# Differences to source rows and columns moved from VectorE to GpSimd and ScalarE, in a deformable convolution followed by a spectral convolution

### What does this kernel compute?

```python
om = _grouped_conv(x, offset_w, offset_b, DG)              # 54 maps: offsets and mask
mask = sigmoid(om[:, 36:]).reshape(B, DG, 9, 64, 64) * 2.0
py = off[:, :, :, 0] + (ky * 2 + grid_y)
px = off[:, :, :, 1] + (kx * 2 + grid_x)
val = _bilinear_gather(xg, py, px) * mask                  # four corners, weights (1-w), w
out = einsum('bgckhw,ogck->bohw', val, w)
x = x + out                                                # x inside is group-normalized
...
x = x + spectral_conv(group_norm(x))                       # layer 1: rfft2, mix, irfft2
```

### What was edited?

The add and the limiting go to GpSimd, the absolute value to ScalarE; VectorE keeps the row hats and the products. The new parts stand in each engine's program as follows.

```diff
@@ gpsimd
+            def distances(n, c):
+                at = PRIME + NCH * n + c
+                d = near[c % 2]
+                pool.wait_ge(s_cp, at + 1)
+                if c > 0:
+                    pool.wait_ge(s_out[2], PRIME + TILES * n + c)
+                elif not (isinstance(n, int) and n == 0):
+                    pool.wait_ge(s_out[2], PRIME + TILES * n - 1)
+                pool.sem_inc(s_pass_pool, 1)
+                pool.tensor_tensor(d[:], omt[:, c].rearrange("p k a u -> p (k a u)")[:, 0:144, None].to_broadcast([128, 144, WIN]), base[:], ALU.add).then_inc(s_near, 1)
+                pool.wait_ge(s_abs, at + 1)
+                pool.sem_inc(s_pass_pool, 1)
+                pool.tensor_scalar(d[:], d[:], 1.0, -1.0, ALU.min, ALU.add).then_inc(s_min, 1)
+
             def step(b, t, main, prep, ahead):
+                if main and t <= 5:
+                    distances(b, t + 2)
                 if t == 0 and prep:
...
                     pool.tensor_copy(xn[:].rearrange("p (e r k) -> p e r k", r=4, k=W // 4),
                                      xpad[:, 2 + 8 * c:10 + 8 * c, 2:2 + W].rearrange("p e (k r) -> p e r k", r=4)).then_inc(s_xn, 1)
+                if prep and t >= 7:
+                    distances(b + 1, t - 7)
@@ scalar
+            def distances(n, c):
+                act.wait_ge(s_near, PRIME + NCH * n + c + 1)
+                act.activation(near[c % 2][:], near[c % 2][:], ACT.Abs).then_inc(s_abs, 1)
...
                 if main:
                     upper_values(b, t)
+                if main and t <= 5:
+                    distances(b, t + 2)
                 if prep and 1 <= t <= 6:
                     normalize(b + 1, t + 1)
...
                 elif prep and t >= 1:
                     maps_sorted(b + 1, t - 1)
+                if prep and t >= 7:
+                    distances(b + 1, t - 7)
@@ vector, hats
-                maps = omt[:, c].rearrange("p k a u -> p (k a u)")
-                dve.wait_ge(s_cp, at + 1)
                 d = near[c % 2]
-                dve.tensor_tensor(d[:], maps[:, 0:144, None].to_broadcast([128, 144, WIN]), base[:], ALU.add).then_inc(s_near, 1)
-                dve.wait_ge(s_near, at + 1)
-                dve.scalar_tensor_tensor(d[:], d[:], -1.0, d[:], ALU.mult, ALU.max).then_inc(s_abs, 1)
-                dve.wait_ge(s_abs, at + 1)
-                dve.tensor_scalar(d[:], d[:], 1.0, -1.0, ALU.min, ALU.add).then_inc(s_min, 1)
                 dve.wait_ge(s_min, at + 1)
                 dve.wait_ge(s_sig, at + 1)
```

More of the change, by code:

```diff
@@ L374, in hats @@
                 at = PRIME + NCH * n + c
-                maps = omt[:, c].rearrange("p k a u -> p (k a u)")
-                dve.wait_ge(s_cp, at + 1)
                 d = near[c % 2]
-                dve.tensor_tensor(d[:], maps[:, 0:144, None].to_broadcast([128, 144, WIN]), base[:], ALU.add).then_inc(s_near, 1)
-                dve.wait_ge(s_near, at + 1)
-                dve.scalar_tensor_tensor(d[:], d[:], -1.0, d[:], ALU.mult, ALU.max).then_inc(s_abs, 1)
-                dve.wait_ge(s_abs, at + 1)
-                dve.tensor_scalar(d[:], d[:], 1.0, -1.0, ALU.min, ALU.add).then_inc(s_min, 1)
                 dve.wait_ge(s_min, at + 1)
                 dve.wait_ge(s_sig, at + 1)
-                dve.scalar_tensor_tensor(rowh[c % 2][:], d[:, 0:72, :], 2.0, maps[:, 144:216, None].to_broadcast([128, 72, WIN]),
+                dve.scalar_tensor_tensor(rowh[c % 2][:], d[:, 0:72, :], 2.0, omt[:, c].rearrange("p k a u -> p (k a u)")[:, 144:216, None].to_broadcast([128, 72, WIN]),
                                          ALU.mult, ALU.mult).then_inc(s_hat, 1)
```

### What did one profiled run look like?

The page is one execution under the profiler, slowest core; times in us unless marked ns, Lnnn a source line. Parts: engine busy times, 40 slices in busy tenths (PEclk is TensorE's granted clock), DMA queues, the critical chain, the costliest instruction groups (busy, mean ns, idle before and its releaser), DMA issues. The chain is left out here.

```text
span 2597.3 us, 67581 instructions
## 1 busy us (share of the span) xinstructions
PE 2138.8 (82%) x27397; PEld 1713.7 (66%) x27397; DVE 1333.6 (51%) x1954; ACT 838.2 (32%) x1572; POOL 99.2 (4%) x90
## 2 busy tenths in 40 slices
PE   5799999999999999999999979975455545555598
PEld 4677677777777677776777759974444444444598
DVE  2765765765765656657656827862222222222255
ACT  2444444444444444444444424430000000000243
POOL 3000000000000000000000000000000000000000
PEclk9999999999999999999999989997868686777899
DMA  3334334233234334333333323219999999999686
GB/s 103 102 87 118 86 88 118 76 87 111 74 86 121 82 83 120 78 110 85 79 80 95 95 82 115 92 66 415 425 424 427 418 427 425 428 421 426 270 338 276
DMA packets 100154, 495.95 MB, mean 191 GB/s; under 512 B 14592, under 2 KB 48768, under 8 KB 69632
## 3 DMA queue, kind: packets, MB, share of 16 engines
q1 hardware_dynamic: 90624, 459.55, 49.6%
q10 hardware_dynamic: 8192, 16.79, 1.7%
q0 software_dynamic: 1152, 16.78, 1.6%
HBM read 425.69 MB, written 67.37 MB: 190 GB/s over the span
## 5 line engine op out<-in xcount | busy, mean ns | idle before, releaser
L1129 PE MATMUL m_ps<-wt,xs 128*16 128x128 f32 x8192 | 361.3, 360 | 321.1 <-DMA wt<-wspec 321.1
L1129 PEld LDWEIGHTS m_ps<-wt,xs 128*16 128x16 f32 x8192 | 299.8, 128 | 382.4 <-issue 338.6
L393 DVE TENSOR_TENSOR outer<-rowh,near 128x768 f32<-128x768 f32 (+1 forms) x448 | 360.4, 854 | 112.1 <-PE turn_ps L529 106.3
L488 PE MATMUL v_ps<-samp,patch 64*64 64x144 f32 x9248 | 348.1, 290 | 53.0 <-DVE val L364 30.5
L311 ACT ACTIVATE samp<-turn_ps 128x512 f32<-128x512 f32 x624 | 345.2, 595 | 138.0 <-PE turn_ps L529 134.7
L488 PEld LDWEIGHTS v_ps<-samp,patch 64*64 64x64 f32 x9248 | 296.7, 136 | 109.1 <-issue 107.9
L1111 DVE COPY ys<-m_ps 128x512 f32<-128x512 f32 x128 | 88.5, 692 | 530.6 <-PE m_ps L1129 530.6
L274 ACT ACTIVATE val<-v_ps 128x432 f32<-128x432 f32 (+2 forms) x432 | 211.0, 497 | 435.8 <-PE v_ps L488 431.9
L529 PEld LDWEIGHTS turn_ps<-ident,outer 128*128 128x128 f32 x2496 | 287.4, 142 | 92.6 <-issue 47.0
L529 PE MATMUL turn_ps<-ident,outer 128*128 128x128 f32 x2496 | 337.4, 275 | 8.7 <-ACT samp L311 3.9
L1198 ACT ACTIVATE rows<-z_ps 128x512 f32<-128x512 f32 x64 | 68.3, 1067 | 767.7 <-PE z_ps L1256 767.6
(11 more groups left out here) (91 smaller groups left out, 1823.6 us busy)
## 6 DMA issues: line engine op xcount, KB each, us to landing
wt<-wspec SPq DMA_DIRECT2D x128, 2048.0 KB, 12.6
patch<-xn_scratch SPq DMA_DIRECT2D x272, 256.0 KB, 4.5
band<-x SPq DMA_DIRECT2D x64, 256.0 KB, 2.7
xn_scratch<-stage SPq DMA_DIRECT2D x64, 256.0 KB, 3.1
x_scratch<-band SPq DMA_DIRECT2D x64, 256.0 KB, 4.5
xin<-x_scratch SPq DMA_DIRECT2D x8, 2048.0 KB, 8.0
y_scratch<-ys ACTq DMA_DIRECT2D x256, 64.0 KB, 7.0
yin<-y_scratch SPq DMA_DIRECT2D x8, 2048.0 KB, 12.0
```

Source lines behind the costliest of these rows:

```text
L393: return dve.tensor_tensor(dst, rows[:, :, :, None].to_broadcast([128, n, WIN, WIN]), cols[:, :, None, :].to_broadcast([128, n, WIN, WIN]) ...
L488: ins = pe.matmul(out[:, k0:, 4 * slot:4 * slot + 4], patch[t % 2][64 * h:64 * h + 64, j, CG * d:CG * (d + 1)], samp[64 * h:64 * h + 64, d ...
L1129: ins = pe.matmul(ps[2 * i + f][32 * j:32 * j + 2 * B, (q % 4) * C:(q % 4 + 1) * C], xs[i][:, y, (1 - r) * B:(3 - r) * B], wt[i][:, r, y, ...
```

### What were the times without the change?

| what | value |
|---|---|
| time of the profiled execution / its span | 2599.16 us / 2597.3 us |
| TensorE busy, whole span | 2138.8 us (82%) |
| busy from 200 to 1600 us of the span (1400 us) | TensorE 1332.16, VectorE 872.33, ScalarE 629.80, GpSimd 65.55 us |
| granted TensorE clock in that stretch | 0.99 |
| VectorE L378 (add) / L380 (absolute value) / L382 (limit), median of 64 each | 1.349 / 1.358 / 0.760 us |
| VectorE L385 (rowh), median of 64 | 0.759 us |
| TensorE v_ps L488 idle for VectorE val L364, whole span | 30.5 us, 9 times |
| GpSimd copy xn L256, mean of 64 | 1.138 us |

### What was expected?

It took TensorE to bound the first layer, busy 1332 of 1400 us; 2604.5 + 25 (late xn) + 42 (eight image starts) gave about 2671 us, predicted as 2670 us with a range of 2628 to 2712 us.

### Did it help?

New time over old: 1.1015, so slower.

The changed kernel takes 2868.51 us (median of 4 runs, 2864.80 to 2872.13) against 2604.41 us, a ratio of 1.1015 with a 95% interval of 1.0999 to 1.1031. It is 264 us slower.

A forecast was written before the change was run, and what follows sets the result against it.

The forecast's parts named there:

- TensorE bounds the layer, and VectorE's 3.47 us per chunk are mostly off the path: First layer: TensorE is busy 1332 of 1400 us, so the 3.47 us each chunk takes off VectorE hardly counts.
- The limit takes 1.7 us on GpSimd, by bounds of 1.0 and 2.5 us: GpSimd's limit of 1152 elements: taken at 1.7 us, between 1.0 us by the memset's rate and 2.5 by the xn copy's.
- The xn copy is 0.7 us late, 35 times, 25 us: Steps 1 to 5: xn, behind the limit, ends at 885.2 us, TensorE's turn is 884.5 us; 25 us lost in all.
- Value copies of the next image start 8 us late, 5.3 us of it is left, eight times, 42 us: Image's last step: absolute value behind the last samp copy moves value copies from 1025.35 to 1033.4 us; 42 us in all.
- some 3 us: Step after the image's last: VectorE wins back some 3 of the 8 us, so sampling is freed 5.3 us later.
- The prediction's rival: Image's end: VectorE has unseen slack, only the shorter first step counts, 3.5 us at seven images, about 2580 us; faster 0.04.
- the 1.2 us worked out from its copies: ScalarE's absolute value: taken at 1.2 us, by its 512-element copies.

### Why was the prediction wrong?

**The main cause.** GpSimd's limit operation takes 4.09 us for 1152 elements, and the change puts it in two places where TensorE's next input stands behind it: ahead of the xn copy in five steps of an image, and, behind ScalarE's last samp copy, ahead of all that VectorE has to finish before the next image's sampling. With the limit alone put back on VectorE the kernel took 2642.8 us for 2868.5; some 20 us of this gain belong to the stall at the loop's edge below, which went too. With the limit left on GpSimd and the two places mended (xn copied first, absolute value taken early) it took 2650.1 us. To mend the length or the places undoes most of the loss either way, so neither is the cause without the other. That the length sets the waits while every link stays in place shows in a kernel whose limit left out its second operation: the limit took 3.12 us, and the kernel 79.5 us less.

**"TensorE bounds the layer, and VectorE's 3.47 us per chunk are mostly off the path": right.** VectorE's busy time fell by 191 us and the kernel was 264 us slower.

**"The limit takes 1.7 us on GpSimd, by bounds of 1.0 and 2.5 us": this is the step that failed.** It measured 4.09 us, outside the bounds. They came from a memset and a copy, which do no arithmetic (and the copy's mean of 1.14 us for 512 elements gives 2.6, not 2.5). With a single operation the instruction took 3.12 us, with both 4.09 us.

**"The xn copy is 0.7 us late, 35 times, 25 us": right place, wrong size.** The same sum with 4.09 us gives 3.1 us and 108 us. TensorE waited 104.7 us for xn, 2.9 us each time, and with xn copied first the kernel took 119 us less.

**"Value copies of the next image start 8 us late, 5.3 us of it is left, eight times, 42 us": right place, wrong size again.** The limit stands in the way twice per image, at its start and again in its second step: with the limit 0.97 us shorter these waits fell by 18.0 us, 2.2 us per image. So with 4.09 us it is 5.3 + 2 x 2.4 = 10.1 us, 81 us in all. TensorE waited 102.2 us more for these copies; the stall of the next point makes 22 us of them, and 80 us are left. The 5.3 us itself is in part luck: it takes "some 3 us" won back, which no row gives, and it looks for the loss in the second step, where TensorE in fact waited 3.3 us (3.65 us before), and 14.7 to 15.0 us at the image starts in the loop. With the absolute value taken early the kernel took 84 us less.

**Not in the prediction: a stall at the loop's edge.** Five times VectorE stood 4.4 to 4.9 us before the first copy of a new pass of the loop, while two packets of instructions were fetched. Its program had become shorter, 1511 instructions for 1583. With both places mended and three idle semaphore increments per chunk, which restore 1583, the kernel took 2624.6 us for 2650.1, 25.5 us less, and TensorE's waits for value copies fell by 21.9 us. The Trainium skill, Runtime: NRT & Kernel Launch, section Instruction fetch mechanics, says that a taken branch whose target lies outside the engine's current window of two pages has to fetch the target's page before execution goes on. The traces agree that a fetch takes place in the gap; why the shorter program falls outside and the longer one doesn't is not shown here.

**Not in the prediction: slower matmuls.** The same matmuls kept TensorE busy 50.5 us longer. After a wait of 2.91 us two conv matmuls took 1.91 us for 1.02, with a granted clock of 0.63 in these 3 us. From 100 to 1500 us it was 0.94, for 0.99 before: a larger share of the time at 1.2 instead of 2.4 GHz. With both places mended and the padding it was 0.99 again, and the busy time 2147.8 us. The price did not follow the waited time: with xn copied first TensorE was busy 24.2 us less than in the changed kernel, with the absolute value taken early only 5.4 us less, though each took 80 to 100 us of waits away. Why is not shown.

**The sum again.** 2604 + 108 + 81 + 22 + 50 gives 2865 us, for 2868.5 measured. The first two terms are the prediction's own with the limit's measured time, the last two are measured and were not in it. So of the 198 us that the prediction lacked, the mis-sized limit makes 122 us, and the stall and the slower matmuls 72 us; with the right limit alone it would have said 2794 us. The mended and padded kernel still lies 20 us above the kernel before. No run takes this apart; in the traces TensorE is busy 9.0 us longer there and waits 6.4 us more for value copies and 5.1 us more for samp copies. The prediction's rival, that VectorE has slack at an image's end and the time is 2580 us, fell: there VectorE is the engine that TensorE waits for.

### What carries over to other kernels?

Before work moves to an engine that looks free (GpSimd was busy 66 of 1400 us here), look for what stands behind it in that engine's program: an order that was harmless for a 1.1 us copy becomes a wait once 4 us of another chain stand ahead of it. An operation that has no row of its own on that engine is to be measured first; a copy or a memset bounds nothing about arithmetic, and here that one number decided between a forecast loss of 67 and one of 189 us. When a rival cause is left over, look at whether the program's length has changed: here a VectorE program that was 72 instructions shorter cost 25.5 us at its loop's edge.

### What did the runs show of the hardware?

- GpSimd took longer for the one-input limit (4.09 us, 1152 elements) than for the add of two inputs (2.19 us, same elements). With one operation in place of two the limit took 3.12 us. The Trainium skill, GPSIMD Engine Reference, section Engine selection, calls GpSimd about 2x slower than VectorE for two inputs and roughly line-rate for one. For the add the trace shows 2.19 against 1.35 us, 1.6x; for the limit it shows 5.4x, and the measurement decides.
- ScalarE's absolute value of 1152 elements took 1.16 us, close to the 1.2 us worked out from its copies (1.08 us for two of 512).
- VectorE's row hats took 1.62 us where they began 0.08 us after a GpSimd copy of 1.08 us, and 0.76 us where GpSimd was idle. The end at 1106.68 us is 0.62 us after that copy's end. So the two did not run side by side at full speed. This is where VectorE's relief fell short: 3.47 us in 64 chunks are 222 us, and its busy time fell by 191 us, while the row hats grew from 0.76 to 1.34 us in the mean, 37 us in all. What it cost the kernel was not measured by itself.
- Other work of VectorE did not slow beside GpSimd: four of its statistics instructions took 2.46 us while GpSimd's add of 2.19 us ran beside them (from 1216.38 us), and 2.47 us in the kernel before, where GpSimd was idle. Its products say nothing of this, as in the changed kernel they hardly overlap GpSimd's work.
